# The end of a four-layer graph network: a buffer for the last state, edge sums ahead of the last transposes, and a last layer chunk by chunk

**Profile.** The page is one execution under the profiler, slowest core; times in us unless marked ns, Lnnn a source line. Parts: engine busy times, 40 slices in busy tenths (PEclk is TensorE's granted clock), DMA queues, the critical chain, the costliest instruction groups (busy, mean ns, idle before and its releaser), DMA issues.

```text
span 2356.0 us, 27771 instructions
## 1 busy us (share of the span) xinstructions
PE 2171.9 (92%) x9986; PEld 1195.9 (51%) x9987; DVE 1015.3 (43%) x2793; ACT 775.2 (33%) x1421; POOL 668.2 (28%) x495
## 2 busy tenths in 40 slices
PE   5899698999899995979999999999999999989998
PEld 3444387555455543444455544555455544555444
DVE  8799899999735563331212211221212111213202
ACT  3677587989723332221111111110111110113100
POOL 3000001010234443334444344434434344440000
PEclk9999956999999997999999999999999999999999
DMA  6200091445311123332222322222222221236582
GB/s 185 70 8 8 11 306 45 153 147 192 120 9 1 28 36 84 60 78 46 31 45 44 67 43 31 47 62 47 31 44 44 63 43 18 33 56 205 219 303 79
DMA packets 185687, 185.13 MB, mean 79 GB/s; under 512 B 110525, under 2 KB 172575, under 8 KB 181610
## 3 DMA queue, kind: packets, MB, share of 16 engines
q1 hardware_dynamic: 119528, 136.57, 18.5%
q0 software_dynamic: 56752, 1.28, 7.5%
q10 hardware_dynamic: 9281, 45.63, 5.3%
HBM read 100.25 MB, written 83.17 MB: 78 GB/s over the span
## 4 chain that ended last, share of the span: by engine, by line
PE 56%; DMA 3%; DVE 1%; issue 1%; ACT 0%; DVEq 0%; ACTq 0%
PE banks L1746 26%; PE banks L1771 21%; PE banks L1868 6%; DMA room<-hnD 3%; PE banks L1824 1%; PE banks L1732 1%; PE banks L1886 0%; PE banks L1833 0%; DMA out_dram<-big 0%; PE banks L1883 0%; DVE HN L2039 0%; DVE banks L2034 0%; ACT banks L1931 0%; DVE HN L2036 0%; PE banks L1849 0%
## 5 line engine op out<-in xcount | busy, mean ns | idle before, releaser
L885 POOL DMA_INDIRECT WT<-lists x321 | 497.1, 1549 | 727.8 <-DMA WT<-lists 720.1
L1746 PE MATMUL banks<-big,room 125*128 125x500 f16 (+1 forms) x3150 | 608.5, 354 | 20.7 <-DMA room<-hnD 16.2
L1746 PEld LDWEIGHTS banks<-big,room 125*128 125x128 f16 x3150 | 306.9, 98 | 312.4 <-DMA room<-hnD 16.9
L1771 PE MATMUL banks<-H,U 128*128 128x500 f32 (+1 forms) x756 | 303.1, 542 | 10.4 <-issue 10.4
L1771 PE MATMUL banks<-aT,V 128*128 128x500 f32 (+1 forms) x756 | 296.5, 539 | 3.0 <-DVE HN L2039 3.0
L1771 PEld LDWEIGHTS banks<-aT,V 128*128 128x128 f32 x756 | 143.3, 190 | 145.3 <-issue 97.7
L1771 PEld LDWEIGHTS banks<-H,U 128*128 128x128 f32 x756 | 142.6, 191 | 140.1 <-issue 102.7
L2027 DVE SCALAR_TENSOR_TENSOR HN<-banks,bh,HN 128x500 f32<-128x500 f32 (+1 forms) x70 | 47.8, 682 | 377.5 <-ACT HN L1929 353.8
L1929 ACT ACTIVATE HN<-banks,bs 128x500 f32<-128x500 f32 (+1 forms) x70 | 44.3, 633 | 381.6 <-PE banks L1771 381.6
L1160 PE MATMUL banks<-room,work 125*128 125x500 f32 (+1 forms) x350 | 153.3, 549 | 8.6 <-ACT room L1085 6.8
L848 PE MATMUL banks<-ohp,ohs 128*125 128x500 f16 x471 | 132.2, 391 | 18.6 <-DVE ohp L763 16.3
(11 more groups left out here) (306 smaller groups left out, 2447.5 us busy)
## 6 DMA issues: line engine op xcount, KB each, us to landing
big<-WT ACTq DMA_DIRECT2D x25, 1562.5 KB, 7.2
WT<-zero SPq DMA_DIRECT2D x39, 980.0 KB, 9.2
hTD<-HN SPq DMA_DIRECT2D x40, 250.0 KB, 2.1
hnD<-stg SPq DMA_DIRECT2D x32, 250.0 KB
room<-hnD SPq DMA_DIRECT2D x4, 2000.0 KB
H<-hTD SPq DMA_DIRECT2D x16, 500.0 KB, 5.0
work<-xhD SPq DMA_DIRECT2D x28, 250.0 KB
hTD<-HN SPq DMA_DIRECT2D x30, 187.5 KB, 2.3
```

The costliest lines, as they stand in the source:

```text
L885: nc.gpsimd.indirect_dma_start(out=WT, out_offset=bass.IndirectOffsetOnAxis(ap=lists[:, 0, t - first:t - first + 1], axis=0), in_=lists[:, ...
L1746: last = nc.tensor.matmul(SUMS[s % 2][half][:, 0:wid(ch)], rows_, A[:, j, cols(ch)], start=(j == 0 and part == 0), stop=(j == T - 1 and pa ...
L1771: last = nc.tensor.matmul(PS[bank][:, 0:w], wt_[:, kt, g:g + 128], v[:, kt, 0:w], start=(n == 0), stop=(n == len(terms) - 1))
```

**Timings so far.**

| what | us |
|---|---|
| three timed runs | 2356.08, 2357.51, 2372.35; median 2357.51 |
| profiled execution | 2356.0 |
| TensorE busy, share of the span | 2171.9 (92%) |
| VectorE, ScalarE busy | 1015.3 (43%), 775.2 (33%) |
| first dense activation on ScalarE starts | 2145.42 |
| first narrow product starts (chain of waits) | 2150.34 |
| transposes forward of chunk 4 start | 2189.01 |
| first tile of the last layer starts (chain) | 2193.84 |
| first bias matmul of the outputs starts (chain) | 2326.79 |
| last VectorE operation | 2350.91, for 0.29 |

**Task.**

```python
# layer 2, five times:
    m = h @ Wl
    agg = segment_sum(m[src], dst)
    gi = agg @ w_ih.T + b_ih;  gh = h @ w_hh.T + b_hh
    r = sigmoid(ir + hr);  z = sigmoid(iz + hz);  ng = tanh(in_ + r * hn)
    h = (1.0 - z) * ng + z * h
# its head:
    y = relu(concatenate([h, x]) @ l0_w.T + l0_b)
    x = x + relu(y @ l1_w.T + l1_b)
# layer 3, on h = max(layernorm(x), 0):
    agg = segment_sum(edge_weight[:, None] * h[row], col)
    out = (agg + h) @ W1.T + b1 + agg * h @ W2.T + b2
    x = x + leaky_relu(out, 0.2)
```

**Modification.** The old state of the very last step is loaded into a buffer of its own, HL, ahead of the loads of the dense head's first weights, and no longer waits for the readers of H. In the head's end, the transposes forward of the last two chunks move behind tile 0 and behind tile 2 of the last layer; chunk 3 of tile 0, whose bank the transposes back use, comes last in it. VectorE adds the last residual in the middle of the normalization before. Tiles 0 to 21 are summed as before; the last three are taken chunk by chunk, with the output products of the chunk before in between. The bias matmuls go; VectorE adds the sum of both biases when it takes the outputs out of PSUM, and does the leaky ReLU that began on ScalarE. The output buffer has three slots instead of two.

```diff
-        RING, HR = 5, 3
+        RING, HR, OR = 5, 3, 3
+        JOINT = T - 3
+        bb, bsum = tb("bb", [P, 2, D]), tb("bsum", [P, D])
+        o = tb("o3", [P, OR, NQ, D])
+        HL = tb("HL", [128, 2, CH])
+        old = lambda s: HL if s == STEPS - 1 else H
@@ sync: state(l, ch)
-                    if s:
+                    if s == STEPS - 1:
+                        sp.wait_ge(hn_out, 32 * (s - 1))
+                    elif s:
                         sp.wait_ge(gate_r, z_g(2 * s - 1))
                         sp.wait_ge(state_r, d_r(2 * s - 1))
                         sp.wait_ge(hn_out, 32 * s)
@@ sync, last step, ahead of the dense loads
+                                state(l, SC - 1)
                                 sp.dma_start(L0[:].rearrange("p a b -> p (a b)"), l0D).then_inc(dense_in, 16)
                                 dense(0)
@@ tensor
-                    if i >= 3:
+                    if 3 <= i <= SC:
                         turned(i - 3)
+                def cell(j, ch):
+                    w = last_rows[ch] * P
+                    return nc.tensor.matmul(PS[ch][:, 0:w], xc[:, j, :], wt[0:P, j % RING, ch * CH:ch * CH + w], start=(j == 0), stop=(j == T - 1))
                 def tile(j):
                     pe.wait_ge(w_in[j % RING], 16 * (j // RING) + 16)
+                    if j:
+                        for ch in range(SC):
+                            last = cell(j, ch)
+                    else:
+                        for ch in (0, 1, 2, 4, 5, 6):
+                            cell(j, ch)
+                        pe.wait_ge(x_r, SC)
+                        last = cell(j, 3)
+                    last.then_inc(w_used, 1)
+                def final(ch):
+                    pe.wait_ge(a_r, ch + 1)
+                    pe.wait_ge(b_r, ch + 1)
+                    for q in range(last_rows[ch]):
+                        for n, v in enumerate((a, b)):
+                            last = nc.tensor.matmul(PS[ch][0:P, q * D:(q + 1) * D], v[:, ch % 2, q * P:(q + 1) * P], W[:, n, :],
+                                                    start=(n == 0), stop=(n == 1))
+                    last.then_inc(o_g, 1)
-                pe.wait_ge(x_r, SC)
-                for j in range(T):
+                for j in range(JOINT):
                     tile(j)
-                    if j == 1:
+                    if j == 0:
+                        turned(SC - 2)
+                    if j == 2:
                         turned(SC - 1)
+                for j in range(JOINT, T):
+                    pe.wait_ge(w_in[j % RING], 16 * (j // RING) + 16)
                 for ch in range(SC):
-                    nc.tensor.matmul(PS[ch][0:P, 0:k * D], ones[:], bb[:, 0:k].rearrange("p q d -> p (q d)"), start=True, stop=False)
+                    for j in range(JOINT, T):
+                        last = cell(j, ch)
+                    last.then_inc(agg, 1)
+                    if ch:
+                        final(ch - 1)
+                final(SC - 1)
@@ scalar
-                for ch in range(SC):
-                    nc.scalar.activation(o[:, ch % 2, 0:k, :], PS[ch][0:P, 0:k * D].rearrange("p (k d) -> p k d", d=D), ACT.Copy, scale=ALPHA).then_inc(small, 1)
@@ vector
+                    if ch == SC - 2:
+                        residual(SC - 1)
+                def summed(ch):
+                    k = last_rows[ch]
+                    dve.wait_ge(o_g, ch + 1)
+                    if ch >= OR:
+                        dve.wait_ge(outs[ch % OR], 16 * (ch // OR))
+                    V_.tensor_tensor(o[:, ch % OR, 0:k, :], PS[ch][0:P, 0:k * D].rearrange("p (k d) -> p k d", d=D),
+                                     bsum[:, None, :].to_broadcast([P, k, D]), ALU.add).then_inc(sum_r, 1)
                 def finish(ch):
-                    dve.wait_ge(small, ch + 1)
-                    V_.tensor_tensor(v, v, ps, ALU.max).then_inc(o1, 1)
+                    dve.wait_ge(sum_r, ch + 1)
+                    V_.scalar_tensor_tensor(v, v, ALPHA, v, ALU.mult, ALU.max).then_inc(bent, 1)
                     V_.tensor_tensor(v, v, x3[:, ch * NQ:ch * NQ + k, :], ALU.add).then_inc(o_r, 1)
```

More of the change, by code:

```diff
@@ L1613, in recurrent @@
         bl0, bl1 = tb("bl0", [128, 2]), tb("bl1", [128, 1])
-        bb, ones = tb("bb", [2, NQ, D]), tb("ones", [2, P])
+        bb, bsum = tb("bb", [P, 2, D]), tb("bsum", [P, D])
         hT = tb("hT3", [128, HR, 2, CH])
@@ L1626, in recurrent @@
         b = tb("b3", [128, 2, CH])
-        o = tb("o3", [P, 2, NQ, D])
+        o = tb("o3", [P, OR, NQ, D])
+        HL = tb("HL", [128, 2, CH])
         wt = tb("wt", [128, RING, N])
         names = ("dense_in", "x3_in", "m0", "a0", "m1", "a1", "tr", "x_r", "chain3", "nb_r", "n_r", "t2", "t2c",
-                 "agg", "a_r", "b_r", "o_g", "o_r", "out0", "out1", "w_used", "small", "o1")
+                 "agg", "a_r", "b_r", "o_g", "o_r", "out0", "out1", "out2", "w_used", "sum_r", "bent", "HL_in")
         (dense_in, x3_in, m0, a0, m1, a1, tr, x_r, chain, nb_r, xh_r, t2, t2c,
-         agg, a_r, b_r, o_g, o_r, out0, out1, w_used, small, o1) = (sem("t_" + n) for n in names)
+         agg, a_r, b_r, o_g, o_r, out0, out1, out2, w_used, sum_r, bent, HL_in) = (sem("t_" + n) for n in names)
         w_in = [sem(f"t_w{i}") for i in range(RING)]
         h_in = [sem(f"t_h{i}") for i in range(HR)]
-        outs = (out0, out1)
+        outs = (out0, out1, out2)
         last_rows = [min(NQ, T - ch * NQ) for ch in range(SC)]
@@ L1656, in state @@
                         sp.wait_ge(hn_out, 32 * s)
-                    sp.dma_start(H[:, 0:halves(l), 0:wid(ch)], hTD[:, 0:halves(l), cols(ch)]).then_inc(H_in, 16)
+                    sp.dma_start(old(s)[:, 0:halves(l), 0:wid(ch)], hTD[:, 0:halves(l), cols(ch)]).then_inc(HL_in if s == STEPS - 1 else H_in, 16)
                 def states_out(l, ch):
@@ L1698, in _ @@
                         pairs_out(l, ch - 1, 0)
-                    state(l, SC - 1)
                     if l < GL - 1:
+                        state(l, SC - 1)
                         states_out(l, SC - 1)
@@ L1707, in _ @@
                 for n, v in enumerate((b1, b2)):
-                    sp.dma_start(bb[n:n + 1], v.rearrange("(o q d) -> o q d", o=1, q=1).to_broadcast([1, NQ, D])).then_inc(x3_in, 16)
+                    sp.dma_start(bb[:, n, :], v.rearrange("(o d) -> o d", o=1).to_broadcast([P, D])).then_inc(x3_in, 16)
                 states_out(GL - 1, SC - 1)
@@ L1717, in _ @@
                     k = last_rows[ch]
-                    sp.dma_start(ot[:, ch * NQ:ch * NQ + k, :], o[:, ch % 2, 0:k, :]).then_inc(outs[ch % 2], 16)
-                sp.wait_ge(out0, 16 * (SC - SC // 2))
-                sp.wait_ge(out1, 16 * (SC // 2))
+                    sp.dma_start(ot[:, ch * NQ:ch * NQ + k, :], o[:, ch % OR, 0:k, :]).then_inc(outs[ch % OR], 16)
+                for i in range(OR):
+                    sp.wait_ge(outs[i], 16 * len(range(i, SC, OR)))
             @block.tensor
@@ L1757, in gates @@
                     pe.wait_ge(aT_r, copied(s, halves(l) - 1))
-                    pe.wait_ge(H_in, 16 * (s + 1))
+                    pe.wait_ge(HL_in if s == STEPS - 1 else H_in, 16 if s == STEPS - 1 else 16 * (s + 1))
                     pe.wait_ge(V_in, 16 * (l + 1))
@@ L1773, in gate @@
                             last.then_inc(gate_r, 1)
-                        gate(3, state_r, u1, 2 * S2 + hf * 128, ((U, H),))
-                        gate(2, curve_r, r_r, hf * 128, ((U, H), (V, aT)))
+                        gate(3, state_r, u1, 2 * S2 + hf * 128, ((U, old(s)),))
+                        gate(2, curve_r, r_r, hf * 128, ((U, old(s)), (V, aT)))
                         gate(4, state_r, hn_r, 2 * S2 + hf * 128, ((V, aT),))
-                        gate(5, state_r, dz_r, S2 + hf * 128, ((V, aT), (U, H)))
+                        gate(5, state_r, dz_r, S2 + hf * 128, ((V, aT), (U, old(s))))
                     turn(l, ch, 0)
@@ L1871, in tile @@
-                    if j < T - 1:
-                        last.then_inc(w_used, 1)
-                pe.wait_ge(x_r, SC)
-                for j in range(T):
+                    if j:
[7 more added lines that the diff above has]
+                    last.then_inc(w_used, 1)
@@ L1875, in _ @@
                     tile(j)
-                    if j == 1:
+                    if j == 0:
+                        turned(SC - 2)
+                    if j == 2:
                         turned(SC - 1)
+                for j in range(JOINT, T):
+                    pe.wait_ge(w_in[j % RING], 16 * (j // RING) + 16)
                 pe.wait_ge(x3_in, 64)
                 for ch in range(SC):
-                    k = last_rows[ch]
-                    pe.wait_ge(a_r, ch + 1)
-                    pe.wait_ge(b_r, ch + 1)
@@ L2020, in gates @@
                     s, w = l * SC + ch, wid(ch)
-                    dve.wait_ge(H_in, 16 * (s + 1))
```

(25 more changed lines are left out.)

**Effect.** Faster: a run takes 0.51% less time than it did.

The changed kernel takes 2349.55 us (median of 16 runs, 2342.11 to 2355.62) against 2360.6 us for the kernel before (16 runs, 2356.08 to 2372.35): a recorded ratio of 0.9949, 95% interval 0.9939 to 0.996 (the two medians alone give 0.9953). It is faster by 0.5%, about 11 us where 21 were forecast, and lies 2.55 us above the forecast range of 2328 to 2347. One of the 16 executions was profiled; its span is 2343.3 us (2356.0 before).

A forecast was written before the change was run, and what follows sets the result against it. The prediction took TensorE to bound the end of the kernel; gains of 7, 4.4 and 9.6 us sum to 21 us, giving 2336.5 us, range 2328 to 2347.

The forecast's parts named there:

- early state, to the first narrow product: Last recurrent step: old state's load gets its own buffer, freeing up to 6.1 us; 7 us at the first narrow product.
- edge sums ahead, to tile 3: Last layer: tile 0 starts ahead of the last normalization, hiding nearly a whole tile, less 0.9 us of delay; 4.4 us.
- end chunk by chunk: Last three tiles: cells and outputs alternate by chunk, VectorE fits under them and ends at 2341.6 instead of 2351.2; 9.6 us.
- the time at which the scatter is done: Start of the dense layer: last scatter issued at 2138.71, plus 1.55 us issue and about 1.7 to land, gives 2142.0.
- a scatter that eats the first two gains: Start of the dense layer: earlier loads hold up the scatter, cancelling the 7 and 4.4 us; no chance of its own.
- strongest way to no gain: TensorE at the 0.59 clock through the end, plus a scatter held up by earlier loads; about 2358 us, no own chance.
- a low clock through the end: End of the kernel: TensorE at the 0.59 clock throughout, making that end 3 us longer; no chance of its own.

**Why the forecast of 21 us fell short, and what in it held.**

**Main cause.** The change brings the dense head's first products 7.5 us earlier (2132.57 against 2140.11), but ScalarE may not begin its part until GpSimd's scatter of edge weights is complete, and in the profiled execution the scatter ended behind that point. ScalarE's first dense activation waited 14.15 us for the scatter, and TensorE stood idle for 6.48 us. That the scatter's end sets the time is shown by moving it alone: started some 40 us later, with nothing else changed, it made the changed kernel 44.1 us slower (2376.57 against 2332.45 us on the same chip), and the change's lead fell from 24.8 us to 9.4. On three chips where the scatter ended ahead of the dense head, the change brought its full gain. As it is, it took 2334.67 and 2332.45 us on two of them, 0.9898 and 0.9895 of the kernel before. On the third it took 2336.1 us, 0.9902, without the last eight scatters, and 2336.17 us, 0.9906, with a hold on later loads that never acted. Two things stay open. Only one of the 16 executions behind the result was profiled; the others (2342.11 us or more) lie above every run that had the early state load and a scatter that was done early (2337.44 or less), so that they too waited is likely, but not shown. And no run took the wait away where the scatter was late.

The three terms, in profiled executions. The first narrow product is the first of the dense head's second layer, which needs ScalarE's activation; tile 3 is the fourth of the 25 tiles that the last layer sums. The first term counts from the end of the preceding chunk's gates (before 2114.35, after 2113.74, on a chip with the early scatter 2111.25) to the first narrow product (2150.34, 2149.29, 2140.31); the second from there to the start of tile 3 (2211.0, 2209.53, 2196.44); the third to the end of the span (2356.0, 2343.3, 2330.3).

| gain in us | forecast | profiled execution of the result | scatter early |
|---|---|---|---|
| early state, to the first narrow product | 7 | 0.4 | 6.9 |
| edge sums ahead, to tile 3 | 4.4 | 0.4 | 4.5 |
| end chunk by chunk | 9.6 | 11.2 | 11.1 |
| sum | 21 | 12.0 | 22.5 |

**Step that failed: the time at which the scatter is done.** The forecast saw the wait, and set its end at 2142.0, from the last scatter's issue at 2138.71 in the trace before, its 1.55 us, and about 1.7 us to land. Both parts were wrong. The 1.7 us were GpSimd's idle time ahead of that issue, which belongs to the scatter before it. A scatter of the row takes 3.1 us to land in the median, but the last one took 6.1 us, in that same trace (the view of this one scatter):

```profile
DMA to landing us min/median/max: 6.1/6.1/6.1
```

So the scatter before ended at 2144.8, 0.6 us ahead of the first dense activation at 2145.42, and there was almost no room to move into: 2.8 of the forecast's 7 us were not there. And the end was taken to stay where it was: it came at 2147.92, 3.1 us later. Its first step started 2.4 us later (925.48 against 923.07), its last one took 7.62 us to land instead of 6.1, and the time between first and last issue was 0.8 us shorter.

What made the row late is not settled. The scatter is a row of 321 steps, each waiting for the one before. One took 10.64 us while the loads of the dense head and of the residual went out, where the median is 3.1; that the loads stretch it is read from this coincidence. The Trainium skill, "DMA: Bandwidth & Descriptors", section "Issuing engines are not separate DMA queues", says that transfers started by different engines run on the same 16 DMA engines and interleave; the trace fits that, with those 10.64 us. The last eleven steps, beside such loads, took 54.6 us from issue to issue (2085.68 to 2140.29) against 49.0 before (2089.72 to 2138.71), so the earlier loads may have a part in the delay. Holding back the head's loads for chunks 3 to 6 could not test it: where that was tried, the scatter was complete before those loads were due (2335.41 us with the hold, 2334.67 without).

The forecast had named a scatter that eats the first two gains, as one half of its strongest way to no gain. That half alone gives 2347.9 us (2357.51 less 9.6), near the 2349.55 measured, but the forecast priced it only together with a low clock through the end. The 2358 us that it gave for both are not what its terms add up to: with an end 3 us longer than forecast they make 2350.9, with one 3 us longer than before 2360.5.

**Step that missed with it: the edge sums.** The forecast of 4.4 us ahead of tile 3 came out where TensorE didn't wait (4.5), but in part by luck. Some 3.8 us were the earlier start of tile 0. The rest is clock, which the forecast did not count here, less 0.3 us for transposes that now stand between the tiles: the kernel before took 11.58 us for tiles 0 and 1, at a mean granted clock of 0.91, where two tiles at full clock take 10.53. In the profiled execution of the result 0.4 was left, because the clock fell. Behind the idle 6.48 us the first narrow products took 3.70 us, at a granted clock of 0.50, where they take 1.68, the next wide ones 5.44 instead of 5.04, and tile 0 took 6.89 instead of 5.26: 4.05 us in all. With the 6.48 us of idle time that is 10.5 us, the whole distance between 12.0 and 22.5. The windows show a mean granted clock of 0.82 from 2150 to 2160 and of 0.79 around tile 0, a mix of 1.2 and 2.4 GHz. The Trainium skill, "TensorE: Matmul & The Clock Gate", section "What's actually happening", says that the throttled clock is the default and recent activity releases it; the trace agrees for the matmuls behind the wait, with 3.70 against 1.68 us. Why tile 0 was slow again in the two executions of the changed kernel that waited (6.89 and 6.95 us) and not in the others (5.25 to 5.26), with about the same short waits ahead of it, no run settles.

**What held.** The early state load: with the last state loaded as before and all else changed, the kernel took 9 us more (2345.24 against 2336.17 us, on one chip, with the scatter early in both), and the profiled executions show 6.8. The end: the last three tiles, their outputs and VectorE's work took 29.3 us from the start of tile 22, where 30.6 were forecast and 40.2 were needed before; TensorE alternates 2.52 us of cells and 1.75 us of outputs at full clock, and VectorE's five operations of 0.67 to 0.70 us fit beside it. The low clock that the forecast feared for the end (0.59) did not come (1.00).

**What to carry to other kernels.**

When you move work ahead, list every wait at the point it moves to, and ask of each how close its releaser is already and what sets that releaser's pace; a margin of some microseconds in one trace of a long serial row of transfers is no margin. Where an experiment seems to cure a loss, look in its trace for whether the edit ever acted, and run the unedited kernel beside it on the same chip.

**What was not expected of the hardware.**

The same 321 scatters took different times from one execution to another. From the issue of the first to that of the last it was 1215.6 and 1214.8 us in the two profiles on record, 1190.1 and 1192.7 us on one chip of the experiments, 1200.8 and 1201.5 us on a second, 1200.8 us on a third, where it took 1209.3 and 1207.0 us when it was started 40 us later. Those 2% of a row that was off the critical path before go with an end of the scatter that moved by some 20 us (2126.2 to 2147.9 in the profiles without a late start), and with a gain of this change that went from 22 to 25 us down to 11. A single step took 3.1 us to land in the median of the two profiles on record, and 3.0 in the others, a small difference in one step that may add up over 321. Whether the chip or something else in the execution makes the row slower, no run here shows.

The last scatter landed 5.8 to 6.3 us after its issue even with no load in flight (5.79 and 6.31 us in the two kernels with the late scatter), where the median of the row is 3.0 to 3.1. With the last eight left out, the one that then came last landed after 2.9 and 3.0 us, so its place at the end of the row is not the reason. It is the only one with a list that is not full (50,000 edges make 390 lists of 128 and one of 80); whether that matters no run here shows, and the cause is open.
